# The last segment's row sums on two engines and its output in halves, and a new order of GpSimd's low parts

### What is the reference?

```python
def _L0_xattn_ref(x, context, w_q, w_k, w_v, w_o, b_o):   # x (4, 512, 256), context (4, 1024, 192), 16 heads of 64
    q = (x @ w_q).reshape(B, Sq, HEADS, DIM_HEAD).transpose(0, 2, 1, 3)
    k = (context @ w_k).reshape(B, Skv, HEADS, DIM_HEAD).transpose(0, 2, 1, 3)
    v = (context @ w_v).reshape(B, Skv, HEADS, DIM_HEAD).transpose(0, 2, 1, 3)
    sim = jnp.einsum('bhid,bhjd->bhij', q, k) * SCALE
    attn = jax.nn.softmax(sim, axis=-1)
    out = jnp.einsum('bhij,bhjd->bhid', attn, v)
    out = out.transpose(0, 2, 1, 3).reshape(B, Sq, INNER)
    return out @ w_o + b_o
...
x = x + _L0_xattn_ref(_layernorm(x, axis=-1), ctx_768, ...)
x = x + _L0_ffn_ref(_layernorm(x, axis=-1), ...)
x = x + _L1_xattn_ref(_layernorm(x, axis=-1), ctx_768, ...)
x = x + _L1_ffn_ref(_layernorm(x, axis=-1), ...)
```

### What was edited?

In the last segment (31) of each attention phase GpSimd adds up only head 0 (7 additions); VectorE adds up head 1 (`last_sums`, 7 additions, counted by a new semaphore `acc1`), after its addition of segment 30's output. `total` waits for both. `finish` replaces `normalise`, `high_output` and `low_output` there: reciprocal, product, high and low part run on columns 0 to 255 and then on 256 to 511, and TensorE's first output half waits for the first of these alone. That output half goes to another PSUM bank (5, not 7). TensorE's `busy` is 24 before the first half and 12 between the halves, where it was 40 before both and 12 after both. Apart from this, GpSimd's `low_values` and `low_weights` for segment i + 1 are issued at the end of segment i, before the low part of the context and not behind it.

```diff
@@ -158,6 +158,10 @@
 
                     def bank_of_values(pair, n):
                         return bank(PLACE["VB"] if n % 2 else SPARE if pair == 0 else PLACE["VA"])
+
+                    def bank_of_output(i, half):
+
+                        return bank(PLACE["VA"] if i + 1 == SEGMENTS and half == 0 else PLACE[f"OUT{half}"])
 
                     def raw_weights(n):
                         return raw_of.get(n, raw[:, :])
@@ -316,25 +320,33 @@
                             pool.wait_ge(sem["whiv"], n + 1)
                             nc.gpsimd.tensor_tensor(wv[:, 1, :], raw_v[:, :], wv[:, 0, :], ALU.subtract).then_inc(sem["wlov"], 1)
 
-                        def segment(i):
+                        def low_parts(i):
+
                             if i % 2 == 0 and i // 2 + 1 < PAIRS:
                                 low_values(i // 2 + 1)
                             if i + 3 < WEIGHTS:
                                 low_weights(i + 3)
+
+                        def segment(i):
                             n = 0
+                            heads = range(2 if i + 1 < SEGMENTS else 1)
                             for kv in range(1, KVT):
-                                for h in range(2):
+                                for h in heads:
                                     pool.wait_ge(sem["exp"], 8 * i + 2 * (kv // 2) + h + 1)
                                     if kv > 1:
-                                        pool.wait_ge(sem["acc"], ACCS * i + n - 1)
+                                        pool.wait_ge(sem["acc"], ACCS * i + n + 1 - len(heads))
                                     a = probs[:, h, 0, :] if kv == 1 else psums[:, h, :]
                                     nc.gpsimd.tensor_tensor(psums[:, h, :], a, probs[:, h, kv, :], ALU.add).then_inc(sem["acc"], 1)
                                     n += 1
+                            if i + 1 < SEGMENTS:
+                                low_parts(i + 1)
                             n = prepares(i)
                             if n is not None:
                                 part, hi, lo = ((slice(0, P), ctx_hi, ctx_lo), (slice(DH, P), ctx_hl, ctx_hl))[n % 2]
                                 par = (i // HP + 1) % 2
                                 pool.wait_ge(sem["acc"], ACCS * (i + 1))
+                                if i + 1 < SEGMENTS and i + 4 < WEIGHTS:
+                                    pool.wait_ge(sem["wlo"], i + 5)
                                 pool.wait_ge(sem["chi"], n + 1)
                                 nc.gpsimd.tensor_tensor(lo[part, par, :], ctx_stage[part, :], hi[part, par, :], ALU.subtract)\
                                     .then_inc(sem["clo"], 1)
@@ -363,6 +375,7 @@
                                 nc.gpsimd.memset(k_hs[DH:DH + 1, par, h, :].bitcast(F32), -1.0).then_inc(sem["one"], 1)
                         pool.wait_ge(sem["one"], 4)
                         low_weights(2)
+                        low_parts(0)
                         for i in range(SEGMENTS):
                             segment(i)
 
@@ -552,6 +565,31 @@
                             dve.wait_ge(sem["ohi"], i + 1)
                             nc.vector.tensor_tensor(o_split[:, 1, :], O, o_split[:, 0, :], ALU.subtract).then_inc(sem["olo"], 1)
 
+                        def last_sums(kvs):
+
+                            for kv in kvs:
+                                dve.wait_ge(sem["exp"], 8 * (SEGMENTS - 1) + 2 * (kv // 2) + 2)
+                                if kv > 1:
+                                    dve.wait_ge(sem["acc1"], kv - 1)
+                                a = probs[:, 1, 0, :] if kv == 1 else psums[:, 1, :]
+                                nc.vector.tensor_tensor(psums[:, 1, :], a, probs[:, 1, kv, :], ALU.add).then_inc(sem["acc1"], 1)
+
+                        def finish():
+
+                            i = SEGMENTS - 1
+                            dve.wait_ge(sem["total"], i + 1)
+                            dve.wait_ge(sem["pv"], i + 1)
+                            dve.wait_ge(sem["out"], 2 * i)
+                            for half in range(2):
+                                cols = slice(2 * half * P, 2 * (half + 1) * P)
+                                nc.vector.reciprocal(inv[:, cols], bank(PLACE["TOTAL"])[:, cols]).then_inc(sem["inv"], 1)
+                                dve.wait_ge(sem["inv"], i + half + 1)
+                                nc.vector.tensor_tensor(O[:, cols], O[:, cols], inv[:, cols], ALU.mult).then_inc(sem["norm"], 1)
+                                dve.wait_ge(sem["norm"], i + half + 1)
+                                nc.vector.tensor_copy(o_split[:, 0, cols], O[:, cols]).then_inc(sem["ohi"], 1)
+                                dve.wait_ge(sem["ohi"], i + half + 1)
+                                nc.vector.tensor_tensor(o_split[:, 1, cols], O[:, cols], o_split[:, 0, cols], ALU.subtract).then_inc(sem["olo"], 1)
+
                         def add_output(i):
                             for half in range(2):
                                 t = i // HP * QT + 2 * half
@@ -560,7 +598,7 @@
                                 if i % HP == 0 and half == 0:
                                     dve.wait_ge(sem["biased"], i // HP + 1)
                                 dve.wait_ge(sem["added"], BEFORE + 2 * (i - 1) + half + 1)
-                                nc.vector.tensor_tensor(rows, bank(PLACE[f"OUT{half}"]), rows, ALU.add).then_inc(sem["added"], 1)
+                                nc.vector.tensor_tensor(rows, bank_of_output(i, half), rows, ALU.add).then_inc(sem["added"], 1)
 
                         def statistics(b, step):
 
@@ -701,9 +739,8 @@
                         low_keys(1, 0)
                         for i in range(SEGMENTS):
                             segment(i)
-                        normalise(SEGMENTS - 1)
-                        high_output(SEGMENTS - 1)
-                        low_output(SEGMENTS - 1)
+                        last_sums(range(1, KVT))
+                        finish()
                         add_output(SEGMENTS - 1)
 
                     @block.tensor
@@ -841,7 +878,11 @@
                                 last.then_inc(sem["pv"], 1)
 
                         def total(i):
-                            pe.wait_ge(sem["acc"], ACCS * (i + 1))
+                            if i + 1 < SEGMENTS:
+                                pe.wait_ge(sem["acc"], ACCS * (i + 1))
+                            else:
+                                pe.wait_ge(sem["acc"], ACCS * i + KVT - 1)
+                                pe.wait_ge(sem["acc1"], KVT - 1)
                             if i == 0:
                                 pe.wait_ge(sem["klo"], 3)
                             if i > 0:
@@ -858,6 +899,7 @@
                                 pe.wait_ge(sem["olo"], i + 1)
                                 pe.wait_ge(sem["wlo"], n + 1)
                             elif i + 1 == SEGMENTS:
+                                pe.wait_ge(sem["olo"], i + 2)
                                 pe.wait_ge(sem["added"], BEFORE + 2 * (i - 1) + 2)
                             else:
                                 pe.wait_ge(sem["qlo"], min(i + 3, SEGMENTS))
@@ -865,7 +907,7 @@
                             o_hi, o_lo = (o_split[:, part, :] for part in range(2))
                             for t in range(2):
                                 rows = slice((2 * half + t) * P, (2 * half + t + 1) * P)
-                                last = split_product(bank(PLACE[f"OUT{half}"])[:, t * DIM:(t + 1) * DIM],
+                                last = split_product(bank_of_output(i, half)[:, t * DIM:(t + 1) * DIM],
                                                      [(o_hi[:, rows], w_hi), (o_hi[:, rows], w_lo), (o_lo[:, rows], w_hi)])
                             last.then_inc(sem["out"], 1)
 
@@ -935,10 +977,10 @@
                         pe.wait_ge(sem["one"], 4)
                         for i in range(SEGMENTS):
                             segment(i)
-                        busy(40, 3)
-                        for half in range(2):
-                            output(SEGMENTS - 1, half)
+                        busy(24, 3)
+                        output(SEGMENTS - 1, 0)
                         busy(12, 3)
+                        output(SEGMENTS - 1, 1)
```

More of the change, by code:

```diff
@@ L94, in build @@
                                           "mt mrow mdma qk exp acc total inv pv norm ohi olo out added staged chi clo "
-                                          "raw1 raw2 pad stat link var sqrt scale xn xn_even tr xhi xlo kept")
+                                          "raw1 raw2 pad stat link var sqrt scale xn xn_even tr xhi xlo kept acc1")
         def attention_phase(tag, weights, value_weights, bias, xres, prefetch, source=None, again=False, keep=False, clear=()):
```

### What does the profiler show before the change?

One profiled execution on the slowest core, in us unless ns is written; L12 is line 12 of the kernel. 1 busy time (PEld: TensorE's weight loads), 2 busy tenths in 40 slices (PEclk: granted clock), 3 DMA queues, 4 the chain that ended last, 5 costly groups with the idle time before them and its releaser, 6 DMA issues. The chain is left out here.

```text
span 2579.2 us, 37876 instructions
## 1 busy us (share of the span) xinstructions
PE 2509.9 (97%) x13304; PEld 1767.7 (69%) x13304; DVE 2084.0 (81%) x2605; ACT 1245.8 (48%) x1776; POOL 1529.2 (59%) x1150
## 2 busy tenths in 40 slices
PE   8999999999999999999999999999999999998896
PEld 6666566666656578888888866666565666656785
DVE  7888888888888587777777788888888888885696
ACT  5555555555555333333333355545555454543385
POOL 5877877777887521101111077778778777863486
PEclk9999999999999999999999999999999999999998
DMA  4122221212221200000000032121222222125112
GB/s 149 46 58 56 58 50 44 76 46 56 62 50 46 74 21 25 18 24 24 24 24 24 25 82 58 46 72 46 55 67 53 53 50 64 42 52 227 55 51 98
DMA packets 117784, 145.12 MB, mean 56 GB/s; under 512 B 63664, under 2 KB 79024, under 8 KB 116624
## 3 DMA queue, kind: packets, MB, share of 16 engines
q1 hardware_dynamic: 115776, 138.22, 20.0%
q0 software_dynamic: 1872, 5.12, 0.6%
HBM read 80.94 MB, written 11.82 MB: 36 GB/s over the span
## 5 line engine op out<-in xcount | busy, mean ns | idle before, releaser
L331 POOL TENSOR_TENSOR L0a_psums<-L0a_psums,L0a_probs 128x512 f32<-128x512 f32 x384 | 478.8, 1289 | 0.0
L331 POOL TENSOR_TENSOR L1a_psums<-L1a_psums,L1a_probs 128x512 f32<-128x512 f32 x384 | 478.8, 1286 | 0.0
L535 DVE TENSOR_REDUCE L1a_row_max<-psum 128x2 f32<-128x2048 f32 x128 | 293.5, 2293 | 57.8 <-PE psum L801 57.8
L535 DVE TENSOR_REDUCE L0a_row_max<-psum 128x2 f32<-128x2048 f32 x128 | 293.5, 2293 | 57.7 <-PE psum L801 57.6
L405 ACT ACTIVATE L0a_probs<-psum 128x1024 f32<-128x1024 f32 x256 | 251.5, 1026 | 106.0 <-PE psum L824 105.8
L405 ACT ACTIVATE L1a_probs<-psum 128x1024 f32<-128x1024 f32 x256 | 251.5, 1026 | 105.1 <-PE psum L824 105.0
L1214 DVE SCALAR_TENSOR_TENSOR xres<-psum,L0e_weights_of,xres 128x256 f32<-128x256 f32 x544 | 225.7, 477 | 24.3 <-PE psum L1426 23.2
L838 PE MATMUL psum<-L0a_probs,L0a_v 128*64 128x512 f32 x1024 | 240.4, 601 | 0.0
L838 PE MATMUL psum<-L1a_probs,L1a_v 128*64 128x512 f32 x1024 | 240.4, 601 | 0.0
L1412 PE MATMUL psum<-xnT_hi,L0e_w_hi 128*128 128x512 f32 x544 | 214.0, 393 | 0.3 <-DVE L0e_hid L1225 0.3
L1412 PE MATMUL psum<-xnT_lo,L0e_w_hi 128*128 128x512 f32 x544 | 213.5, 392 | 0.0
(11 more groups left out here) (390 smaller groups left out, 6120.3 us busy)
## 6 DMA issues: line engine op xcount, KB each, us to landing
L0a_k_hs<-L0a_k_st SPq DMA_DIRECT2D x64, 256.0 KB, 3.6
L1a_k_hs<-L1a_k_st SPq DMA_DIRECT2D x64, 256.0 KB, 3.6
L0a_raw<-in_attention SPq DMA_DIRECT2D x33, 384.0 KB, 3.4
L1a_raw<-in_attention SPq DMA_DIRECT2D x33, 384.0 KB, 3.4
L1weights<-in_sorted SPq DMA_DIRECT2D x2, 6144.0 KB, 23.2
L0a_q_hh<-L0a_q_hh SPq DMA_DIRECT2D x64, 128.0 KB, 2.3
L1a_q_hh<-L1a_q_hh SPq DMA_DIRECT2D x64, 128.0 KB, 2.3
ctx_stage<-in_experts SPq DMA_DIRECT2D x19, 384.0 KB, 3.0
```

The source lines that it names most:

```text
L331: nc.gpsimd.tensor_tensor(psums[:, h, :], a, probs[:, h, kv, :], ALU.add).then_inc(sem["acc"], 1)
L535: nc.vector.reduce_max(row_max[:, qt, 0:33:32], psum[:, 0:4 * BANK].rearrange("p (h k) -> p h k", h=2), axis=AX.X).then_inc(sem["max"], 1)
```

### How long did it take before?

| | |
|---|---|
| time, median of 3 runs | 2584.11 us (2584.03 to 2584.72) |
| time of the profiled execution | 2581.48 us |
| its span in the profile | 2579.2 us |
| granted TensorE clock, mean of the span | 0.992 |
| busy: PE | 2509.9 us (97%) |
| busy: DVE | 2084.0 us (81%) |
| busy: POOL | 1529.2 us (59%) |
| busy: ACT | 1245.8 us (48%) |
| last additions of the row sums begin (layer 0, layer 1) | 873.0 us, 2337.6 us |

### What was predicted before the run?

The change was taken to act at each attention phase's end, where no next segment hides the tail. Tails of 5.0 to 6.2 us and at most 0.4 from GpSimd's order became 5.9: 2584.1 to 2578.2 us, range 2576.6 to 2580.4.

### What happened to the run time?

Change in run time: -0.34%.

The changed kernel takes 2574.86 us (median of 6 runs, 2570.47 to 2575.97) against 2584.22 us before (6 runs): a ratio of 0.9966, 95% interval 0.9956 to 0.9976, which is 8.8 us less (6.2 to 11.4). That is faster by more than 0.2%, and outside the range of the prediction on the fast side.

A forecast was written before the change was run, and what follows sets the result against it.

The forecast's parts named there:

- GpSimd's new order: In the attention phases: takes away at most the 0.4 us TensorE waited once for low parts of value weights.
- Sharing the row sums: At each attention phase's end: VectorE's seven additions end before the products with the values; the reciprocal starts 2.1 us earlier.
- Output in halves: At each attention phase's end: from the reciprocal to the last addition 7.6 us instead of 8.02.
- What held the block's end: At each attention phase's end: 2.5 us gained if VectorE held it, 3.1 if the 12 transposes did.
- The clock: Router's products after idle TensorE: up to twice their time for several us, both layers, about 2590 us; slower 0.04.
- The sum: Whole kernel: 2584.1 less 5.9 is 2578.2 us; faster by over 0.2% had chance 0.64.

### Why was the prediction wrong?

**The step that failed: GpSimd's new order was put at 0.4 us at most; it gave 5.5.** The prediction looked for TensorE's waits for GpSimd's results and found one of 0.4 us, which the changed kernel has still. But the order acts through VectorE. In the third segment of a batch VectorE works out variances, and its first operation for them (128x4 or 128x8, two SBUF inputs) took 1.48 us before, because it ended only with the GpSimd operation that was running, the low part of the weights. With the new order another GpSimd operation runs there, the low part of the context, which ends 0.93 us earlier in the segment, and VectorE's takes 0.55. Everything behind it on VectorE comes earlier, and TensorE's wait of some 0.5 us for the low part of the output is gone. The segment falls from 27.0 to 26.24 us, seven times: 3.19 us in layer 0 and 2.35 in layer 1. With the new order alone the kernel took 0.9974 (0.9964 to 0.9983) of the time before, 6.7 us less, and the same seven segments fell by the same amounts. With the old order kept, and GpSimd's low part of the weights put behind the variance, that operation took 0.17 us and the segments fell by the same 5.5 us, at a ratio of 0.9976 (0.9967 to 0.9986). This is the main cause of the measured gain of 8.8 us, and the term that the sum lacked. The trace of before had it: TensorE's idle time ahead of the value projections was put down to VectorE's low part of the output, and one small operation had a median of 1469 ns and a minimum of 167.

**Sharing the row sums: right in kind, the size a little off.** Foreseen were 2.1 us between the last product with the values and the reciprocal; it was 1.79 (3.31 to 1.52). VectorE's seven additions were put at 0.70 us each, ending before the products, so that the sum over the partitions would follow the products. They took 6.67 us, not 4.9, and ended 0.30 us behind the products: the sum over the partitions followed the additions. The first two ran beside GpSimd's last and took 1.01 and 1.58 us, against 0.69 for the later ones, and there are 0.10 us between one addition and the next, which waits for it. The price of 0.70 had been read from additions with one input in PSUM, which kept their 0.69 us beside GpSimd.

**Output in halves: it gave next to nothing.** From the reciprocal's start to the last addition's end 8.02 us were to become 7.6; 7.94 came, a gain of 0.08 and not 0.4. VectorE's chain to the low part was put at 5.9 us and took 6.19 (5.54 in one piece). A pass over 256 columns takes 0.42 to 0.43 us where one over 512 takes 0.69, so half an operation costs well over half the price. No run has the halves alone; these lengths are from the trace of the changed kernel.

**What held the block's end.** The prediction left open whether VectorE or the 12 transposes behind the last output did (2.5 or 3.1 us per phase). It was the transposes: the next transfer came 0.26 us behind them. In the changed kernel it comes 0.29 us behind VectorE's last addition, and 0.84 behind it before, so taking the transposes from the end gave 0.55 us. Taken from the kernel before alone, they made layer 1's tail 0.50 us shorter. The tail gained 2.41 and 2.38 us per phase (in layer 0: 1.79 from the sharing, 0.08 from the halves, 0.55 from the transposes), 4.8 in all, against 5.0 to 6.2 foreseen.

**The clock.** The prediction named the fall of the clock as the way to a slower kernel, at 2590 us, with a chance of 0.04 for slower. The fall came in both layers in all three profiles of the new tail as it stands (six stretches), but it cost 1.6 us in layer 0 and 1.3 to 1.6 in layer 1: it covers some 6 to 8 of the router's products, which followed one another after 0.43 us and not 0.23, and no longer stretch. With six small transposes behind the last output it was gone in both layers of the one profile.

**The sum.** 5.5 us from the segments and 4.8 from the tails, less 3.1 for the clock, is 7.2; the runs say 8.8 (6.2 to 11.4), and a second set for the same kernel 9.6 (5.9 to 12.9). Both intervals hold 7.2. Taken from 2584.1, 7.2 would give 2576.9, just inside the range of 2576.6 to 2580.4: the segments' 5.5 us brought the time to the edge of the range, and no run says where the last 1.6 us come from; between executions the expert phases alone differ by more (613.43 to 615.69 us from layer 0's expert block to layer 1's first segment, with the router at the full clock). The prediction took its 5.9 from terms of 5.0 to 6.2 and at most 0.4 without showing how. Its largest chance was for faster, and that side came, but in part by luck: with the new tail alone the kernel took 0.9984 (0.9974 to 0.9994) of the time before, 0.16% faster at its middle.

**What stays open.** Why the clock falls in the new tail. With the last twelve transposes taken from the kernel before, TensorE was idle for the same 2.33 and 2.35 us ahead of the router and its products ran at the full clock in both layers. So the idle time there does not decide by itself. What TensorE did ahead of it differs: the new tail has three pauses of 0.41 to 0.76 us and shorter rows of transposes, the old one a pause of 2.15 to 2.21 us ahead of the sum over the partitions and a row of 40 transposes. Nor does the old tail always keep the clock: in two of its eight stretches, with the same instructions up to there as in the others, the clock fell behind that pause, and the tail was 0.3 us longer. Chance from one execution to the next is therefore not excluded, and no run tells these apart.

### What carries over to other kernels?

Look for instructions of one shape whose longest duration is many times the shortest: a small VectorE operation with both inputs in SBUF that ends together with a GpSimd operation is a wait that no idle time shows. Where such an operation lies ahead of a chain that TensorE needs, moving GpSimd's long operation can be worth as much as shortening the chain: here it was worth 5.5 us, whether the low part of the weights came earlier or 1.4 us later. And when a tail is tightened, look at the granted clock of the first products of the next stage.

### What did the runs show of the hardware?

The hold works in both directions. In the changed kernel's shared row sums GpSimd's and VectorE's additions, both from SBUF, hold each other up where they meet; GpSimd's last two and VectorE's first three in layer 0:

```profile
861.80 2.96 POOL L339 TENSOR_TENSOR L0a_psums<-L0a_psums,L0a_probs 128x512 f32<-128x512 f32 x2
```

```profile
862.62 1.01 DVE L575 TENSOR_TENSOR L0a_psums<-L0a_probs 128x512 f32<-128x512 f32 x1
863.73 2.38 DVE L575 TENSOR_TENSOR L0a_psums<-L0a_psums,L0a_probs 128x512 f32<-128x512 f32 x2
```

GpSimd's two took 2.96 us from start to end, where the two ahead of them took 2.73; the last alone took 1.54 and not 1.28. VectorE's first two took 1.01 and 1.58 us, each of the later ones 0.69. Sharing a sum between the two engines gave less here than the two rates added.

A pause of 2.32 to 2.35 us ahead of the router's products went with a fall of TensorE's clock to half in six stretches of six in the new tail, and in none of two in the old tail without its last transposes; pauses of 1.57 to 1.69 us went with none in eight. In the old tail, a pause of 2.15 to 2.21 us ahead of the sum over the partitions went with a fall in two of eight.
